# Normalisations ahead of the second graph layer and of the mixture: mean subtracted before the transposes, inverse root multiplied in after the products

**Profile.** How to read it: one execution, slowest core, us unless ns; L and a number is a source line. 1 busy time by engine, 2 the same in 40 slices (tenths; PEclk the granted TensorE clock), 3 DMA queues, 4 the chain that set the end, 5 groups by cost and what they waited for, 6 DMA issues and landing times.

```text
span 356.8 us, 3674 instructions
## 1 busy us (share of the span) xinstructions
PE 347.3 (97%) x1414; PEld 219.1 (61%) x1414; DVE 136.3 (38%) x255; ACT 71.9 (20%) x136; POOL 4.6 (1%) x10
## 2 busy tenths in 40 slices
PE   8799999999999999999999899999999999999996
PEld 6488756565666565567765456556654556576473
DVE  2750204110410133832702569999306032042323
ACT  2200002000200012212310545433201114125311
POOL 0000000000000001000000200000000000000000
PEclk9899999999999999999999999999999999999999
DMA  8999998868786878686997399998786052000001
GB/s 250 399 369 336 421 399 309 295 217 318 278 277 252 279 267 319 243 312 218 374 440 332 121 428 427 419 423 304 265 294 237 0 177 90 0 0 2 0 0 44
DMA packets 11703, 90.39 MB, mean 253 GB/s; under 512 B 1797, under 2 KB 2309, under 8 KB 2858
## 3 DMA queue, kind: packets, MB, share of 16 engines
q1 hardware_dynamic: 11690, 90.21, 66.8%
HBM read 89.81 MB, written 0.39 MB: 253 GB/s over the span
## 4 chain that ended last, share of the span: by engine, by line
PE 92%; DVE 3%; DMA 2%; issue 1%; ACT 0%; SPq 0%; ACTq 0%; DVEq 0%
PE B L229 68%; PE B L209 4%; PE B L637 3%; DMA ring<-in_chunks 2%; PE B L475 2%; PE B L275 2%; PE B L246 2%; PE B L222 1%; PE B L303 1%; PE B L287 1%; PE B L648 1%; PE B L290 1%; PE B L217 1%; PE B L265 1%; PE B L416 0%
## 5 line engine op out<-in xcount | busy, mean ns | idle before, releaser
L229 PE MATMUL B<-ring,nodT 128*128 128x384 f32 x288 | 96.5, 486 | 0.0
L229 PEld LDWEIGHTS B<-ring,nodT 128*128 128x128 f32 x288 | 53.7, 190 | 35.0 <-issue 2.3
L229 PE MATMUL B<-ring,zh 128*128 128x384 f32 x144 | 47.6, 486 | 0.0
L229 PEld LDWEIGHTS B<-ring,zh 128*128 128x128 f32 x144 | 26.9, 190 | 17.4
L229 PE MATMUL B<-ring,xnt 128*128 128x384 f32 x96 | 34.4, 507 | 2.2 <-DMA ring<-in_chunks 2.2
L890 DVE BATCH_NORM_STATS2 st<-B 128x6 f32<-128x384 f32 x12 | 6.8, 566 | 70.8 <-PE B L229 68.5
L229 PEld LDWEIGHTS B<-ring,xnt 128*128 128x128 f32 x96 | 18.7, 198 | 15.1 <-issue 4.2
L229 PE MATMUL B<-ring,agg 128*128 128x384 f32 x72 | 23.7, 486 | 0.0
L229 PE MATMUL B<-ring,mix 128*128 128x384 f32 x72 | 23.6, 486 | 0.0
L1112 DVE RECIPROCAL ept<-agg 128x384 f32<-128x384 f32 x8 | 20.4, 2553 | 0.3
L689 ACT ACTIVATE std<-mv,con 128x1 f32<-128x1 f32 x8 | 2.4, 295 | 89.4 <-DVE mv L897 72.5
(11 more groups left out here) (226 smaller groups left out, 354.3 us busy)
## 6 DMA issues: line engine op xcount, KB each, us to landing
ring<-in_chunks SPq DMA_DIRECT2D x64, 1152.0 KB, 5.4
moe<-in_moe_w SPq DMA_DIRECT2D x1, 4608.0 KB, 26.6
vec<-in_vecs SPq DMA_DIRECT2D x1, 2304.0 KB, 12.0
early<-in_chunks SPq DMA_DIRECT2D x2, 1152.0 KB, 15.1
moe<-in_edge SPq DMA_DIRECT2D x1, 2048.0 KB, 14.0
zh<-in_w_edge SPq DMA_DIRECT2D x1, 768.0 KB
early<-in_bias_rows SPq DMA_DIRECT2D x1, 576.0 KB, 26.8
X<-in_x SPq DMA_DIRECT2D x2, 192.0 KB, 2.4
```

The lines of the kernel that those rows point to most:

```text
L229: last = mm(bank[:, 0:HALF], lhsT[:, k, :], chunk[:, k * HALF:(k + 1) * HALF], start=start and k == 0, stop=stop and k == KT - 1)
```

**Starting point.**

| What | Value |
|---|---|
| median of 3 runs | 358.69 us (356.89 to 359.0) |
| time of the profiled execution | 358.59 us |
| its span in the trace | 356.8 us |
| PE (TensorE matmuls) busy | 347.3 us, 97% |
| DVE (VectorE) busy | 136.3 us, 38% |
| ACT (ScalarE) busy | 71.9 us, 20% |
| chain of work that ended last | PE 92%, DVE 3%, DMA 2% |
| mean granted TensorE clock | 0.994 of full speed |

**Reference program.**

```python
def _layernorm(x, axis=-1, eps=1e-05):
    m = jnp.mean(x, axis=axis, keepdims=True)
    v = jnp.var(x, axis=axis, keepdims=True)
    return (x - m) / jnp.sqrt(v + eps)
...
xn = _layernorm(x, axis=-1)
x = x + _L1_gnn_ref(xn, edge_index, ...) + _L1_mix_ref(xn[None], ...)[0]
x = x + _L1_ffn_ref(_layernorm(x, axis=-1)[None], ...)[0]
```

**Modification.** In both places VectorE writes the rows with only the mean subtracted, and forms the reciprocal of the root behind that. What is read from the products is multiplied by `rstd`, one value for each partition: in ScalarE's evictions of `h`, `q` (within the Gelu), `v` and the first expert factor (within the Silu) through the scale of the activation, in VectorE's of `k`, the router's logits and the second factor through an operation with that scalar. `save`, a copy, becomes an `Identity` activation with a scale where that happens. The dummy products ahead of the transposes go from 25 to 22 and from 10 to 7. The square root at the start of ScalarE's program reads another constant tile and no longer has VectorE wait for it.

```diff
--- before.py
+++ after.py
@@ -528,7 +528,7 @@
             down(1, 1)
 
 
-            busy(B[2], 25)
+            busy(B[2], 22)
             pe.wait_ge(S("xn2_ready"), 1)
             transposes(tiles(nodes, 0), B[4]).then_inc(S("xn2_tr"), 1)
             pe.wait_ge(S("xn2_ready"), 2)
@@ -620,7 +620,7 @@
                    stop=True).then_inc(S("x3_done"), 1)
 
 
-            busy(B[2], 10)
+            busy(B[2], 7)
             pe.wait_ge(S("xl3_ready"), 1)
             transposes(tiles(nodes, 0), B[4]).then_inc(S("xl3_tr"), 1)
             busy(B[2], 1)
@@ -698,8 +698,8 @@
                 return t[:, 3 * h:3 * h + 3, :].rearrange("p k n -> p (k n)")
 
 
-            act.wait_ge(S("first_set"), 1)
-            A(std[:, :], mv[:, 1:2], ACT.Sqrt).then_inc(S("first_root"), 1)
+            act.wait_ge(S("selx_set"), 1)
+            A(gate[0:96, 0:1], selx[:, 0:1], ACT.Sqrt)
             act.wait_ge(S("con_loaded"), 16)
             root(1)
             act.wait_ge(S("xn_tr"), 1)
@@ -803,14 +803,16 @@
             save(flat(nodT, 0), h3(B[4]), "xn2T0_saved")
 
             act.wait_ge(S("gat_h1_done"), 1)
-            save(flat(agg, 0), h3(B[0]), "h1_saved")
+            act.wait_ge(S("rstd_ready"), 1)
+            A(flat(agg, 0), h3(B[0]), ACT.Identity, scale=rstd[:, 0:1]).then_inc(S("h1_saved"), 1)
             act.wait_ge(S("gat_h1_done"), 2)
-            save(flat(agg, 1), h3(B[1]), "h1_saved")
+            A(flat(agg, 1), h3(B[1]), ACT.Identity, scale=rstd[:, 0:1]).then_inc(S("h1_saved"), 1)
             act.wait_ge(S("gat_logit"), 1)
             A(blk[:, P:2 * P], blk[:, P:2 * P], ACT.Exp).then_inc(S("gat_exp"), 1)
             for h in range(2):
                 act.wait_ge(S("units_done"), R_L1 + 1 + h)
-                A(mix[:, 0, h * HALF:(h + 1) * HALF], h3(B[2 + h]), ACT.Gelu).then_inc(S("mq1_ready"), 1)
+                A(mix[:, 0, h * HALF:(h + 1) * HALF], h3(B[2 + h]), ACT.Gelu,
+                  scale=rstd[:, 0:1]).then_inc(S("mq1_ready"), 1)
             for h in range(2):
                 act.wait_ge(S("gat1_done"), h + 1)
                 for i in range(3):
@@ -820,7 +822,8 @@
                 last.then_inc(S("g1T_saved"), 1)
             for h in range(2):
                 act.wait_ge(S("units_done"), R_L1 + 5 + h)
-                save(mix[:, 2, h * HALF:(h + 1) * HALF], h3(B[h]), "mv1_saved")
+                A(mix[:, 2, h * HALF:(h + 1) * HALF], h3(B[h]), ACT.Identity,
+                  scale=rstd[:, 0:1]).then_inc(S("mv1_saved"), 1)
             act.wait_ge(S("mq1_tr"), 1)
             save(flat(xnT, 0), h3(B[6]), "mq1T0_saved")
 
@@ -850,7 +853,8 @@
                 act.wait_ge(S("xl3_ready"), h + 1)
                 save(X[:, h * HALF:(h + 1) * HALF], h3(B[h]), "x_saved")
             act.wait_ge(S("moe_up_done"), 1)
-            A(z[:, 0:FH], B[2][:, :], ACT.Silu).then_inc(S("silu_ready"), 1)
+            act.wait_ge(S("rstd_ready"), 2)
+            A(z[:, 0:FH], B[2][:, :], ACT.Silu, scale=rstd[:, 0:1]).then_inc(S("silu_ready"), 1)
             act.wait_ge(S("moe_h_tr"), 1)
             save(ept[:, 0:2 * P], B[6][:, 0:2 * P], "moe_hT_saved")
             act.wait_ge(S("moe_shift"), 1)
@@ -898,15 +902,25 @@
                 dve.wait_ge(S("std_ready"), k)
                 link(V.reciprocal(rstd[:, :], std[:, :]))
 
+            def mean_of(k):
+
+                need(base[0] + chain[0])
+                V.bn_aggr(mv[:, :], st[:, :, :].rearrange("p a b -> p (a b)")).then_inc(S("var_ready"), 1)
+                dve.wait_ge(S("var_ready"), k)
+
+            def inverse_root(k):
+                dve.wait_ge(S("std_ready"), k)
+                V.reciprocal(rstd[:, :], std[:, :]).then_inc(S("rstd_ready"), 1)
+
+            def center(o, i):
+                return V.tensor_scalar(o, i, mv[:, 0:1], None, ALU.subtract)
+
             def norm(o, i):
                 return V.tensor_scalar(o, i, mv[:, 0:1], rstd[:, 0:1], ALU.subtract, ALU.mult)
 
-            V.memset(mv[:, :], 1.0).then_inc(S("first_set"), 1)
-
             for h in range(2):
                 dve.wait_ge(S(f"x{h}_loaded"), 16)
                 stats(h, halves(X)[h])
-            dve.wait_ge(S("first_root"), 1)
             spread_of(1)
             for h in range(2):
                 norm(halves(xn)[h], halves(X)[h]).then_inc(S("xn_ready"), 1)
@@ -1139,9 +1153,10 @@
             for h in range(2):
                 need(x2[h])
                 stats(h, halves(X)[h])
-            spread_of(7)
-            for h in range(2):
-                norm(halves(nodes)[h], halves(X)[h]).then_inc(S("xn2_ready"), 1)
+            mean_of(7)
+            for h in range(2):
+                center(halves(nodes)[h], halves(X)[h]).then_inc(S("xn2_ready"), 1)
+            inverse_root(7)
             dve.wait_ge(S("xn2_tr"), 2)
             V.tensor_copy(flat(nodT, 1), h3(B[5])).then_inc(S("xn2T1_saved"), 1)
 
@@ -1173,12 +1188,14 @@
                 V.tensor_copy(blk[:, 2 * P:3 * P], B[7 - 4 * g][:, 0:P]).then_inc(S("alphaT_saved"), 1)
 
             mvs = blk[:, 2048:2048 + D]
+            dve.wait_ge(S("rstd_ready"), 1)
             dve.wait_ge(S("h1_saved"), 2)
             attention_dots(0, agg[:, :, :].rearrange("p k n -> p (k n)"))
             attention_weights(0, B[6])
             for h in range(2):
                 dve.wait_ge(S("units_done"), R_L1 + 3 + h)
-                V.tensor_copy(mix[:, 1, h * HALF:(h + 1) * HALF], h3(B[4 + h])).then_inc(S("mk1_saved"), 1)
+                V.tensor_scalar(mix[:, 1, h * HALF:(h + 1) * HALF], h3(B[4 + h]), rstd[:, 0:1], None,
+                                ALU.mult).then_inc(S("mk1_saved"), 1)
             for h in range(2):
                 dve.wait_ge(S("units_done"), R_L1 + 7 + h)
                 link(V.tensor_copy(ept[:, h * HALF:(h + 1) * HALF], h3(B[2 + h])))
@@ -1190,15 +1207,18 @@
             for h in range(2):
                 dve.wait_ge(S("x3_done"), h + 1)
                 stats(h, h3(B[h]))
-            spread_of(8)
-            for h in range(2):
-                norm(halves(nodes)[h], h3(B[h])).then_inc(S("xl3_ready"), 1)
+            mean_of(8)
+            for h in range(2):
+                center(halves(nodes)[h], h3(B[h])).then_inc(S("xl3_ready"), 1)
+            inverse_root(8)
             dve.wait_ge(S("xl3_tr"), 2)
             V.tensor_copy(flat(nodT, 1), h3(B[5])).then_inc(S("xl3T1_saved"), 1)
 
             dve.wait_ge(S("route1_done"), 1)
             l8, w8, m8 = rt[:, 8:16], rt[:, 16:24], rt[:, 24:32]
-            link(V.tensor_tensor(l8, B[6][:, 0:E_MOE], col[:, G_RB1:G_RB1 + E_MOE], ALU.add))
+            dve.wait_ge(S("rstd_ready"), 2)
+            link(V.scalar_tensor_tensor(l8, B[6][:, 0:E_MOE], rstd[:, 0:1], col[:, G_RB1:G_RB1 + E_MOE],
+                                        ALU.mult, ALU.add))
             link(V.tensor_reduce(rt[:, 50:51], l8, AX, ALU.max))
             V.tensor_scalar(rt[:, 32:40], l8, rt[:, 50:51], None, ALU.subtract).then_inc(S("moe_shift"), 1)
             link(V.scalar_tensor_tensor(w8, l8, rt[:, 50:51], con[:, K_W8:K_W8 + 8], ALU.is_equal, ALU.mult))
@@ -1210,7 +1230,8 @@
             for p in range(2):
                 dve.wait_ge(S("moe_up_done"), 2 + p)
                 part = slice(p * FH // 2, (p + 1) * FH // 2)
-                V.tensor_tensor(hm[:, part], B[3 + p][:, part], z[:, part], ALU.mult).then_inc(S("moe_h_ready"), 1)
+                V.scalar_tensor_tensor(hm[:, part], B[3 + p][:, part], rstd[:, 0:1], z[:, part], ALU.mult,
+                                       ALU.mult).then_inc(S("moe_h_ready"), 1)
             dve.wait_ge(S("moe_exp"), 1)
             link(V.reciprocal(rt[:, 52:53], rt[:, 48:49]))
             o16 = blk[:, 0:HALF].bitcast(bf16)
```

**Forecast.** TensorE was taken to bound the kernel, busy for 97% of the span, waiting for VectorE's chain in both places. Savings of 2 x 0.53 = 1.06 us gave 357.6 us, range 356.0 to 358.9.

**Outcome.** The kernel needs nearly the same time, 0.33% less.

| | before | after |
|---|---|---|
| median of 20 runs | 358.07 us (356.83 to 359.44) | 356.42 us (355.24 to 358.1) |
| ratio, 95% interval | | 0.9967 [0.9952, 0.9982] |
| profiled execution, its time and span | 358.59 and 356.8 us | 357.44 and 355.6 us |
| PE busy | 347.3 us | 346.2 us |
| ACT busy | 71.9 us | 72.6 us |

A forecast was written before the change was run, and what follows sets the result against it.

The forecast's parts named there:

- one term too small: Both places: centering was expected to take as long as the normalisation, which reads the same tile; 0.53 us left a place.
- The path: First transpose's weight load, both places: waits for the normalisation and not for the dummies, 0.64 and 0.47 us.
- The sum: Both places: root and reciprocal leave VectorE's chain, 2 x 0.53 = 1.06 us saved.
- The level: Whole kernel: predicted time 357.6 us, with 356.0 to 358.9 as the range.
- The dummies: Ahead of the transposes: three fewer are 0.70 us less, ending at least as early as the transposes may start.
- The evictions: Behind the products: counts kept, a multiplication gained; a tenth more for an eviction should not show in the first place.
- The rival: Scaled evictions: own function tables, one 1.28 us load on either stage's chain, 360.2 us; no chance of its own given.
- The start: Kernel's start: the first square root loses only its own operand's memset; the input's arrival still decides; no size given.

**Why the prediction was right, with one term too small.**

**Main cause.** In both places VectorE no longer waits for ScalarE's root and its own reciprocal before it writes what TensorE transposes. From the start of the aggregation of the statistics to a mark in the products behind (the first weight load from the ring, and the router's first product), the first stage went from 9.96 to 9.37 us and the second from 7.95 to 7.36, 1.18 us together. The times give 0.33% of 358.07 us, with an interval from 0.6 to 1.7 us; that this too comes to 1.18 is chance in its last digits. With the inverse root alone put back ahead of the centering (the subtraction of the mean), both stages returned to 9.97 and 7.96 us and the time to 1.0009 of before, with an interval from 0.9984 to 1.0034 that leaves out the changed kernel's 0.9967. In that kernel VectorE began the reciprocal 0.07 us later behind the root than before, which cancelled the 0.06 us that the shorter centering saved. With the centering made as long as the normalisation instead, the changed kernel's stages took 9.43 and 7.42 us, 0.53 us less than before in each. So 0.53 us of each place's 0.59 are the root's and the reciprocal's, and 0.06 are the centering's.

**The path.** The prediction held that the transposes wait for VectorE and not for the dummy products. That held. Before, the weight load of the first transpose waited 0.64 and 0.47 us for the normalisation. With three dummies fewer in the old kernel and nothing else changed, the stages stayed at 9.96 and 7.95 us, and TensorE merely idled 0.80 and 0.63 us.

**The sum.** It put 0.53 us on each place: 0.56 us between aggregation and normalisation, less one hand-over from one instruction to the next, taken as some 0.03 us. The hand-over measured 0.04 us, so that term held within 0.01 us. The step that failed is that centering takes as long as the normalisation. It takes 0.416 us from SBUF against 0.478, and 0.612 us from PSUM against 0.674. When the centering was made to multiply by a column of ones as well, it took 0.476 and 0.673 us and each stage grew by 0.06 us. With that term the sum is 2 x (0.53 + 0.06) = 1.18 us in place of 1.06.

**The level.** 357.6 us was counted from a median of 358.69 us over 3 runs. Over 20 runs the kernel before measured 358.07, which explains 0.6 us of the 1.2 between the 357.6 forecast and the 356.42 measured; another 0.12 is the centering, and the rest, 0.5 us, lies within the spread of runs. That spread is of the size of the gain: another 29 runs of the kernel before had a median of 357.28 us. So that the forecast time came within 1.2 us says little; what confirms the mechanism are the stages.

**The dummies.** The prediction took three dummy products fewer as 0.70 us less, a tenth of ten dummies' 2.32 us for each. They were 0.64 us less (2.32 to 1.68 us), as consecutive products overlap by 0.16 us and one more adds 0.22. That was still enough to let the transposes go, and it was needed. With all of them kept in the changed kernel the transposes queued behind the dummies, and the stages took 9.59 and 7.75 us: 0.61 us of the 1.18 were lost. The expectation before that run was that most would be lost, because it took the end that the trace gives a row of products as the moment from which the next can start; in both places the transposes started 0.16 us ahead of it.

**The evictions.** They became longer by more than the tenth that the prediction allowed, and it did not show. ScalarE's of `h` took 0.58 us in place of 0.49, a fifth more, and VectorE's of `k` 0.61 in place of 0.55. The 49.4 us of products between the two places stayed within 0.01 us. The section "What ACT_TABLE_LOAD costs" of the Trainium skill's page "ScalarE: Activation LUTs" states that each scale or bias given as a column adds about 93 ns to an activation; the trace agrees, with 0.488 and 0.581 us for the eviction of `h`.

**The rival.** The slower case, 360.2 us, was that the scaled evictions bring function tables of their own, at 1.28 us a load. The trace has 12 table loads on ScalarE before and 12 after. The section "Table sets: the hidden batching unit" of the Trainium skill's page "ScalarE: Activation LUTs" says that cheap functions such as copy and identity are in every set, and the trace agrees: `Identity` in place of the copy brought none.

**The start.** That the arrival of a load decides there, and not the first square root's operand, held, though it was the constants' load and not the input's: the root of the first normalisation waited for it in both kernels, and started at 4.70 us before and 5.76 us after. That difference need not come from the change: in the old kernel with three dummies fewer, where the start is untouched, the root started at 5.59 us. The aggregation of the first place started at 273.66 us before and at 273.69 us after, so nothing of the gain was made ahead of it in these two executions.

**The clock.** In stretches of 5 and 8 us around both places the granted clock is 1.00 of full speed (the 2.4 GHz level) before and after, though TensorE now idles 0.21 us ahead of the first transposes. It was 1.00 as well in the old kernel with three dummies fewer, where TensorE idled 0.80 and 0.63 us; in these two places a gap of that size cost no clock.

**What to carry to other kernels.**

A per-row factor that commutes with a matrix product need not be ready before it: subtract the mean, transpose, multiply, and apply the inverse root where the products are read out anyway. Here it paid what the root's round trip took on the chain, 0.53 us a place, and 0.06 us more for the shorter operation. For that TensorE had to be waiting there, and whatever filled the wait (here the dummy products) had to be cut by as much: with the filler left as it was, half of the gain was lost. The longer evictions cost nothing in this kernel, whose evicting engines mostly wait for the products; look at the stretch between two marks on the bottleneck, not at the evictions.

**What the runs showed of the hardware that was not expected.**

A second operation with a column operand adds 0.06 us to VectorE's `tensor_scalar` over 384 columns, 0.416 to 0.476 us from SBUF and 0.612 to 0.673 us from PSUM. Whether the operation or the column costs it was not separated. The VectorE evictions that gained a column grew by as much: 0.55 to 0.61 us and 0.42 to 0.48 us. A VectorE reciprocal behind two waits in a row started 0.10 us after the root that it needed had ended, against 0.03 to 0.04 us behind one wait; that the second wait is the cause was not tested. Products of constants, each 0.38 us long by its row in the trace, began 0.22 us apart, and the transposes behind them began 0.16 us ahead of the last one's end.
